# Two-layer transformer on one core: P*V of the first half in two double blocks a step, twelve buffers of weights, outputs a position later

## The edit

- Layer 0: blocks 0 and 1 of P*V are issued together at position 9, blocks 2 and 3 together at position 2 of the next step, right behind the Gram matmuls. Before, the blocks stood at positions 6, 10, 14 and 2. Layer 1 keeps positions 5, 8, 11 and 2.
- The ring of buffers for the softmax weights has 12 entries and not 8, and its index counts on over batches and layers.
- The transpose of the output, its way back, the output projection, the projection of V and the update stand a position later; the projection up and its update a position earlier, and some steps of the experts' normalization move.

```diff
--- before.py
+++ after.py
@@ -133,15 +133,19 @@
                         self.b_chunks += [(region, ab, kt, range(2), 0), (region, ab, kt, range(2, 4), 0)]
                 self.block_last.append(len(self.b_chunks) - 1)
         self.NA, self.NBC, self.NK = len(self.a_chunks), len(self.b_chunks), len(self.block_last)
+
+        self.weighed_at = {5: (0,), 8: (1,), 11: (2,)} if causal else {9: (0, 1)}
+        self.weighed_late = (3,) if causal else (2, 3)
         self.block_of = [next(k for k in range(self.NK) if self.block_last[k] >= c) for c in range(self.NBC)]
         self.sig = Signals(lambda nm: sem(f"a{index}_{nm}"), causal)
 
-    def probs_at(self, n, c):
-
-        return (n * self.NBC + c) % NP
-
-
-NP = 8
+    def probs_at(self, b, c):
+
+        before = sum(NB * layer.NBC for layer in self.layers[:self.index])
+        return (before + b * self.NBC + c) % NP
+
+
+NP = 12
 E, HE, R = 8, 32, 64
 GW = HE + P + 1
 FIRST_STEP, LAST_STEP = -5, 2 * NB + 4
@@ -149,16 +153,16 @@
 
 
 AT = (
-    dict(F_GRAM=2, TX=1, LAST_PV=2, F_TX=3, QK=4, TMAX=5, F_LOSS=5, TOUT=7, F_UP=8, TBACK=10,
-         F_H=11, Y=12, V=13, F_DOWN=15, PV_AFTER=3, M_KR=None, M_TX=None, M_V=None,
-         STATS=2, F_MOMENTS=3, CENTRE=4, COSINES=6, ROPE_SUM=7, F_EXPERT=6, DIVIDE=8, F_UPDATE=9,
-         F_STATS=10, F_BIAS=12, UPDATE=13, F_CENTRE=14,
+    dict(F_GRAM=2, TX=1, LAST_PV=2, F_TX=3, QK=4, TMAX=5, F_LOSS=5, TOUT=8, F_UP=7, TBACK=11,
+         F_H=11, Y=13, V=14, F_DOWN=15, M_KR=None, M_TX=None, M_V=None,
+         STATS=2, F_MOMENTS=3, CENTRE=4, COSINES=6, ROPE_SUM=7, F_EXPERT=6, DIVIDE=9, F_UPDATE=8,
+         F_STATS=2, F_BIAS=12, UPDATE=14, F_CENTRE=10,
          M_MIXED=None, M_GATE=None, M_CENTRE=None, M_STATS=None,
-         F_HID=0, MOVE_X=2, OUT=3, F_MOVE_X=4, MOVE_Q=5, MOVE_K=6, SWAP=5, MOVE_MAX=6, ROUND1=7, ROUND2=9, MOVE_BACK=10,
-         F_RELU=13, MOVE_V=14, M_ACT=None, M_SQUARE=None, M_MOVE_X=None,
-         SPLIT=0, RSTD=3, BIAS=5, SINES=6, REST1=8, REST2=10, F_RSTD=12, M_RSTD=None, M_DELTA=None),
+         F_HID=0, MOVE_X=2, OUT=3, F_MOVE_X=4, MOVE_Q=5, MOVE_K=6, SWAP=5, MOVE_MAX=6, ROUND1=7, ROUND2=9, MOVE_BACK=11,
+         F_RELU=13, MOVE_V=15, M_ACT=None, M_SQUARE=None, M_MOVE_X=None,
+         SPLIT=0, RSTD=3, BIAS=5, SINES=6, REST1=8, REST2=10, F_RSTD=4, M_RSTD=None, M_DELTA=None),
     dict(TX=0, F_DOWN=1, F_GRAM=1, F_TX=2, M_V=1, LAST_PV=2, QK=3, F_LOSS=3, V=4, TOUT=6, TMAX=6, F_UP=7, M_TX=8,
-         TBACK=9, M_KR=9, F_H=10, Y=11, PV_AFTER=3,
+         TBACK=9, M_KR=9, F_H=10, Y=11,
          STATS=0, F_STATS=1, M_CENTRE=1, M_STATS=2, F_MOMENTS=2, M_GATE=3, M_MIXED=4, F_EXPERT=4, COSINES=5,
          F_CENTRE=6, DIVIDE=7, ROPE_SUM=8, F_UPDATE=8, CENTRE=9, F_BIAS=11, UPDATE=11,
          M_SQUARE=0, MOVE_X=1, F_HID=2, OUT=3, F_MOVE_X=3, SWAP=4, MOVE_Q=4, MOVE_K=4, MOVE_V=5, MOVE_MAX=7,
@@ -378,7 +382,7 @@
                 pool.wait_ge(sig.exp_done, it.count(it.layer.NBC, c + 1))
                 pool.sem_inc(apart, 1)
                 n = len(groups)
-                tile = probs[:, it.layer.probs_at(it.n, c), :].rearrange("p (g q) -> p g q", g=n)[:, :, 0:P]
+                tile = probs[:, it.layer.probs_at(it.b, c), :].rearrange("p (g q) -> p g q", g=n)[:, :, 0:P]
                 nc.gpsimd.affine_select(out=tile, in_=tile, compare_op=ALU.is_ge, fill=0.0, base=0,
                                         pattern=[[0, n], [1, P]], channel_multiplier=-1)\
                     .then_inc(sig.probs_ready, 1)
@@ -496,7 +500,7 @@
                     last = it.before(1)
                     k = last.layer.block_of[c - NP + last.layer.NBC]
                     act.wait_ge(last.layer.sig.pv_done, last.count(last.layer.NK, k + 1))
-                nc.scalar.activation(probs[:, layer.probs_at(it.n, c), :], bank_b[c % 2][:, :], ACT.Exp)\
+                nc.scalar.activation(probs[:, layer.probs_at(it.b, c), :], bank_b[c % 2][:, :], ACT.Exp)\
                     .then_inc(sig.exp_done, 1)
 
             def move_x(it):
@@ -957,7 +961,7 @@
                         mm = nc.tensor.matmul(
                             bank_o[32 * j:32 * j + 32, region * T + q0:(region + 1) * T],
                             vpad[:, it.n % 2, kt, h * 32:(h + 1) * 32],
-                            probs[:, layer.probs_at(it.n, c), i * nq:(i + 1) * nq],
+                            probs[:, layer.probs_at(it.b, c), i * nq:(i + 1) * nq],
                             start=(ab == 0 and kt == 0), stop=(ab == 1 and kt == NT - 1))
                 mm.then_inc(sig.pv_done, 1)
 
@@ -1204,11 +1208,11 @@
                     if p == at["F_GRAM"] and S.ffn(-4):
                         f_gram(S.ffn(-4))
                     if p == at["LAST_PV"] and done:
-                        weigh(done, done.layer.NK - 1)
+                        for k in done.layer.weighed_late:
+                            weigh(done, k)
                     if it:
-                        for k in range(it.layer.NK - 1):
-                            if p == it.layer.block_last[k] + at["PV_AFTER"]:
-                                weigh(it, k)
+                        for k in it.layer.weighed_at.get(p, ()):
+                            weigh(it, k)
                     if p == at["F_TX"] and S.ffn(-3):
                         f_transpose_x(S.ffn(-3), S)
                     if p == at["QK"] and head:
```

## The program it belongs to

```python
def attention(x, w_qkv, w_out, causal):        # 16 heads of 8
    q, k, v = split(x @ w_qkv)
    att = einsum('bhqd,bhkd->bhqk', q, k) / sqrt(8)     # layer 1: masked above the diagonal
    out = einsum('bhqk,bhkd->bhqd', softmax(att), v)
    return out @ w_out

x = L0_attn_x                                            # (32, 256, 128) float32
x = x + attention0(layernorm(x))                         # with biases
x = x + experts(layernorm(x))      # base + the adapter of the expert (of 8) with the least loss
x = x + attention1(layernorm(x))                         # causal, with rotary embedding
x = x + mix(layernorm(x))          # sigmoid(r) * (relu(k)**2 @ W_v), r and k of x and x shifted
```

## Baseline

| what | value |
|---|---|
| median of the runs | 1217.83 us |
| the profiled execution, its span | 1223.59 us, 1221.9 us |
| TensorE busy, whole span | 1141.4 us (93%) |
| VectorE, ScalarE, GpSimd busy | 79%, 67%, 49% |
| 300 to 600 us: TensorE busy | 299.55 of 300 us, granted clock 1.00 |
| 300 to 600 us: VectorE, ScalarE busy | 246.33 us, 217.65 us |
| 900 to 1160 us: TensorE busy | 252.30 of 260 us |
| a group of two score matmuls, start to start (308.24 to 308.46 us) | 0.22 us |
| a maximum of a chunk, start to start when back to back (319.60 to 320.20 us) | 0.60 us |

### Its profile

How to read it: one execution, slowest core, us unless ns; L and a number is a source line. 1 busy time by engine, 2 the same in 40 slices (tenths; PEclk the granted TensorE clock), 3 DMA queues, 4 the chain that set the end, 5 groups by cost and what they waited for, 6 DMA issues and landing times. The chain is left out here.

```text
span 1221.9 us, 37377 instructions
## 1 busy us (share of the span) xinstructions
PE 1141.4 (93%) x13196; PEld 817.5 (67%) x13196; DVE 962.4 (79%) x2399; ACT 815.8 (67%) x1794; POOL 598.4 (49%) x1131
## 2 busy tenths in 40 slices
PE   1599999999999999999999898999999999999985
PEld 1256676767777767677666666777777777777664
DVE  3478878888888788888886767888888899888853
ACT  1158777777777777777676655777777777777671
POOL 3333323323323333233233556777878777777661
PEclk9999999999999999999999989999999999999996
DMA  7545444343343434433434234444454555444400
GB/s 224 138 105 127 105 101 101 86 114 90 92 115 84 100 98 94 109 92 90 111 71 116 65 78 100 113 113 115 111 122 108 124 123 124 120 114 107 98 12 22
DMA packets 107356, 126.21 MB, mean 103 GB/s; under 512 B 15361, under 2 KB 95906, under 8 KB 97826
## 3 DMA queue, kind: packets, MB, share of 16 engines
q1 hardware_dynamic: 104352, 118.31, 40.3%
q10 hardware_dynamic: 2818, 5.51, 1.5%
HBM read 84.46 MB, written 37.75 MB: 100 GB/s over the span
## 5 line engine op out<-in xcount | busy, mean ns | idle before, releaser
L499 ACT ACTIVATE probs<-b 128x512 f32<-128x512 f32 x896 | 529.8, 597 | 306.0 <-PE b L934 302.7
L679 DVE TENSOR_REDUCE negmax<-a 128x2 f32<-128x512 f32 (+1 forms) x896 | 601.3, 682 | 145.2 <-PE a L913 139.9
L913 PE MATMUL a<-kstack,qstack 72*128 72x256 bf16 (+1 forms) x2048 | 354.6, 265 | 15.7 <-DMA kstack<-parts_scratch 12.1
L934 PE MATMUL b<-qstack,kstack 75*128 75x256 bf16 (+1 forms) x2048 | 345.1, 260 | 2.4 <-DMA qstack<-maxT 1.2
L913 PEld LDWEIGHTS a<-kstack,qstack 72*128 72x128 bf16 x2048 | 174.5, 99 | 126.5 <-DVE negmax L679 49.2
L957 PE MATMUL o<-probs,vpad 128*32 128x256 f32 (+1 forms) x4096 | 247.4, 359 | 0.3
L382 POOL TENSOR_SCALAR_AFFINE_SELECT probs<-probs 128x256 f32<-128x256 f32 (+1 forms) x384 | 189.1, 498 | 98.6 <-ACT probs L499 96.4
L934 PEld LDWEIGHTS b<-qstack,kstack 75*128 75x128 bf16 x2048 | 182.7, 98 | 28.4 <-ACT probs L499 4.1
L957 PEld LDWEIGHTS o<-probs,vpad 128*32 128x32 f32 x4096 | 109.5, 109 | 79.4 <-issue 16.4
L393 POOL TENSOR_TENSOR resid<-qk,parts 128x512 f32<-128x512 f32 x64 | 73.8, 1154 | 100.2 <-ACT parts L546 99.9
L910 PE MATMUL a<-mask,ident_bf 128*128 128x256 bf16 (+1 forms) x384 | 119.9, 312 | 1.2 <-DMA kstack<-parts_scratch 0.6
(11 more groups left out here) (134 smaller groups left out, 1730.5 us busy)
## 6 DMA issues: line engine op xcount, KB each, us to landing
qstack<-parts_scratch SPq DMA_DIRECT2D x192, 192.0 KB
kstack<-parts_scratch SPq DMA_DIRECT2D x192, 192.0 KB
parts_scratch<-parts SPq DMA_DIRECT2D x64, 384.0 KB, 2.6
parts_scratch<-parts SPq DMA_DIRECT2D x64, 128.0 KB, 2.5
out_dram<-x_sb SPq DMA_DIRECT2D x32, 128.0 KB, 7.1
qstack<-maxT SPq DMA_DIRECT2D x64, 24.0 KB
w_late<-in_w_late_dram ACTq DMA_DIRECT2D x1, 1345.0 KB, 20.3
f_down<-in_wa_down_dram SPq DMA_DIRECT2D x32, 32.0 KB
```

The lines of the kernel that those rows point to most:

```text
L499: nc.scalar.activation(probs[:, layer.probs_at(it.n, c), :], bank_b[c % 2][:, :], ACT.Exp)\
L679: nc.vector.tensor_reduce(out=negmax[:, it.n % 2, qt, heads[0]:heads[-1] + 1], in_=bank_a[c % 2][:, :].rearrange("p (h k) -> p h k", k=key ...
L913: mm = nc.tensor.matmul(ps[:, i * keys:(i + 1) * keys], qstack[0:KROWS, it.n, h * T + qt * P:h * T + qt * P + P], kstack[0:KROWS, it.n, h ...
L934: mm = nc.tensor.matmul(bank_b[c % 2][:, i * nq:(i + 1) * nq], kstack[0:KROWS + MROWS, it.n, h * T + kt * P:h * T + kt * P + P], qstack[0: ...
```

## Timing with the edit

New time over old: 1.0227, so slower.

The changed kernel takes 1249.95 us (median of 6 runs, 1244.17 to 1257.4) against 1219.63 us (6 runs, 1215.09 to 1230.99): ratio 1.0227, 95% interval 1.0187 to 1.0267. It is slower, clear of the noise, and above the 1243 us that the range of the prediction allowed; whether it is slower by over 2% stays open, as the interval holds 2%. The ratio is estimated from all runs and is not the quotient of the two medians, which is 1.0249 and lies in the interval. The profiled executions have spans of 1245.5 us and 1221.9 us.

What follows compares the result with a forecast made beforehand. TensorE was taken to set the first half's time, busy 299.55 of 300 us. A step's -0.48 + 0.40 + 0.35 = +0.27 us, times 32, gave +8.6 us: 1226 us, 1204 to 1243 with 8 chances in 10.

Steps and rivals of the forecast that it cites:

- The switches: First half, P*V on TensorE: two stretches fewer, each 0.10 us going in and 0.14 coming out, give back 0.48 us a step.
- The wait of the projection up: First half, position 7: TensorE waits 0.40 us a step for the loss that VectorE copies after the maximum of position 6.
- The wake-up: At the projection up, after VectorE's copy of the loss ends: TensorE needs some 0.1 us to wake.
- The wait of the projection down: First half, position 15: TensorE waits for the update, now at position 14; 0.35 us a step taken of 0.50.
- The sum from the rows: From score group 12 to the projection down: VectorE needs 3.24 us, TensorE 2.74 us, a wait of 0.50 us.
- all but the steady steps: Only the first half's step was counted, +0.27 us times 32, +8.6 us; for the second half nothing was counted.
- The other side: First half: both waits fall into time TensorE already lost, switches saved in full, 1203 us; no chance of its own given.
- The ring of 12 buffers: In the second half only the buffers grow, and nothing was counted for it.

Runs made afterwards that it cites:

- both waits taken out: Changed kernel, double blocks kept, with projection up and its update, output projection, projection of V, its move and the update each put back a position: 1226.19 us, ratio 1.0009.

## Afterwards

### Why the prediction was right in direction and wrong in size

The prediction said: two switches of P*V fewer give back 0.48 us a step; the projection up will wait 0.40 us for the loss, the projection down for the update, of whose 0.50 us it counted 0.35; in sum +0.27 us a step, times 32, 1226 us, at most 1243. The kernel took 1249.95 us against 1219.63 us. (The projections up and down are the experts' matmuls at positions 7 and 15. The update is VectorE's addition of a projected output to x; a score group is the two score matmuls of A or B at one position, 0.22 us of TensorE.)

**The main cause.** Grouping P*V takes TensorE's own work away from positions 6, 10 and 14, and under that work the results of VectorE and ScalarE became ready. With P*V grouped and all other work at its old positions, a step of the first half was 19.45 us long instead of 18.76 (ratio 1.0204). In the changed kernel, single blocks in place of the double ones brought the step from 19.35 back to 18.89 us. The other moves of the change are worth +0.13 us a step with single blocks and -0.10 us with double ones. So the grouping costs 0.46 to 0.69 us a step, net of the switches it saves; the moved outputs are not the cause by themselves. They decide which instruction waits: with the double blocks and all other work at its old place, it was the transpose of the output, for a move on ScalarE, 0.76 us.

**The switches: right.** The single blocks held TensorE for 1.00, 1.00, 1.00 and 0.98 us, the double ones for 1.86 and 1.84 us; with two entries of 0.09 us less, 0.46 us a step are saved against 0.48 forecast, and 0.06 us more in the way back of the output, which stood right behind a block before (0.28 us, now 0.22). The Trainium skill says in TensorEngine Tiling (Array Packing), Key Properties, that changing the tiling mode drains TensorE. By that rule each stretch of 32-column tiles costs something on the way in and out, and the trace agrees: 0.09 us in, 0.14 us out.

**The wait of the projection up: right in place, a little small.** It waited 0.44 us and lost 0.07 us more in its first matmuls, 0.51 against 0.40 forecast. The wake-up that the prediction put at 0.1 us is 0.15 us, at both waits.

**The wait of the projection down: the term that was mis-sized.** The sum from the rows was 0.50 us, and the prediction cut it to 0.35 on the thought that VectorE might enter that stretch ahead. It does not: it stands idle for want of scores for 0.84 us ahead of position 10 and 0.17 us ahead of position 12, and begins the maximum of position 12 0.42 us after TensorE has begun the scores (309.60 to 310.02 us), as the sum had it. The sum also left out the wake-up at this wait, 0.15 us, which the prediction had counted at the first one. The loss there is 0.48 us at the projection down and 0.15 us at score group 15 before it, 0.63 us: the 0.50 and the wake-up. Together the waits cost 1.14 us a step and not 0.75; less 0.52 us for the switches, and 0.03 us that the projection down is shorter behind its wait, this gives the +0.59 us measured, where +0.27 was forecast. Over 26 steady steps that difference is 8.3 us, of some 15 us by which the span grew more than forecast.

**What is left out: all but the steady steps.** The span grew by 23.6 us, 15.5 us of it in the 26 steps from batch 0 to batch 26. The prediction multiplied its step by 32 and counted nothing else; this is the other step that failed. From batch 26 to 33, where the pipeline passes from layer 0 to layer 1, 6.6 us more were lost. There VectorE's work for the rotary embedding (the cosines, at 633.66 us, for which it stands idle 0.38 us until ScalarE is done) comes ahead of the copy of the loss, which begins at 634.27 us, and the wait of the projection up is 1.35 us. The same wait one step earlier, of 1.34 us, leaves the matmuls at full speed; behind this one they run at half:

```profile
614.14 0.46 PE L1157 MATMUL mt<-w_late,f_xnT 128*128 128x128 f32 x2 [1.34 <-DVE f_negloss L805]
...
614.66 0.39 PE L1157 MATMUL mt<-w_late,f_xnT 128*128 128x128 f32 x2
...
632.83 0.38 PE L938 MATMUL b<-qstack,kstack 75*128 75x256 bf16 x2
634.56 0.77 PE L1157 MATMUL mt<-w_late,f_xnT 128*128 128x128 f32 x2 [1.35 <-DVE f_negloss L805]
...
635.55 0.63 PE L1157 MATMUL mt<-w_late,f_xnT 128*128 128x128 f32 x2
```

The table of stretches of the changed kernel, behind the one wait and around the other; the third number from the end is the granted clock:

```profile
614.00:622.00 8.00, 7.86 (x81) 6.18 (x82) 6.91 (x17) 5.06 (x10) 2.66 (x3) 1.00 0.21 60
628.00:636.00 8.00, 6.65 (x67) 4.95 (x59) 5.88 (x19) 5.05 (x11) 2.92 (x5) 0.88 0.32 68
636.00:640.00 4.00, 4.00 (x27) 2.69 (x30) 2.38 (x6) 2.02 (x4) 1.16 (x1) 0.50 0.07 14
```

The clock falls to its lower level, 1.2 GHz, and the step lasts 23.49 us at a mean clock of 0.85, where before it lasted 19.71 us at 1.00. That is 3.8 us more, where the three steps around it lost 0.7 to 0.8 us each, so about 3 us of it are the clock's. The Trainium skill says in TensorE: Matmul & The Clock Gate, Part 1, that the throttled state is the default and activity releases it; the trace agrees so far as this fall came behind a wait, but the equal wait 20 us earlier left the clock at 1.00, and so did two of 1.34 us in the kernel that groups P*V and leaves all other work at its old place. With the double blocks kept and both waits taken out, the clock fell in this stage all the same, in a step of 23.06 us. So the wait is not shown to be the cause of the fall.

The 4.25 us by which batch 0 is late come largely from half speed too; this is read from the rows, as the table of stretches gives a granted clock of 1.00 there: at 83.18 us a double block still takes 3.64 us, where later ones take 1.93, and full speed comes at about 88 us, while before it came at 79 us and a P*V at 80.01 us already took its 1.07 us. The same work reaches 79 us in both within 0.1 us. With the projection up back at position 8, full speed came at 79 us and batch 0 was late by 0.82 us only, though that projection has not begun by then; with both moves back it was 0.56 us early. So this part is not tied to a cause here, and chance in the one execution is not excluded.

**The other side did not come.** As the strongest way to be wrong, the prediction named a kernel whose waits cost nothing and whose saving is kept in full, 1203 us. With both waits taken out and the double blocks kept, the step is 18.74 us, not 18.3: the scores themselves then wait for VectorE, 0.28 us at position 8 and 0.15 us at position 15. The saving on the switches was real, and was given back at the two banks of A. That kernel's ratio is 1.0009 (0.9972 to 1.0047).

The ring of 12 buffers, added to the kernel before, changed nothing (ratio 0.9991, 0.9954 to 1.0028; a step of 18.76 us), as forecast.

### What to carry to other kernels

Where one engine is busy all the time and issues in order, its own work between a request and its use is what hides the other engines. Before grouping such work to save switches, take each instruction that stood behind it, and compare the work left on the busy engine with the round of the others (here 0.43 us to start, 0.60 us a maximum, 0.15 us to wake; 1.18 us for two positions that offer 0.89 us). Take such a sum at its full value, with the wake-up at each wait, and look at the stretches where the pipeline changes its mix: here the same wait was 1.35 us there instead of 0.44.

### What the hardware showed

- A wait of TensorE of 1.35 us was followed by matmuls at half speed (0.63 us for a pair that takes 0.39) and a stretch of 4 us at clock 0.50; a wait of 1.34 us one step earlier in the same execution was followed by pairs of 0.39 us and a clock of 1.00. The length of the last wait does not tell whether the clock falls.
- Going from full-width matmuls into a block of P*V in 32 columns cost 0.09 us, and coming out 0.14 us; two blocks back to back have each once.
- A kernel with equal steady steps can lose by the clock. The one with both waits removed was 0.12 us ahead of before at batch 26 and 8.10 us behind at batch 36. Between 600 and 800 us its granted clock was 0.93, before 0.97; by an estimate from these two, 0.04 of 200 us, the clock accounts for some 8 us. These are single executions; the medians of the two kernels do not differ (ratio 1.0009). The table of stretches of the kernel before:

```profile
600.00:800.00 200.00, 190.49 (x2321) 137.06 (x2319) 149.33 (x384) 129.97 (x280) 104.17 (x200) 0.97 0.39 92
```

The same of the kernel with both waits removed:

```profile
600.00:800.00 200.00, 189.41 (x2231) 136.19 (x2230) 143.39 (x369) 123.33 (x266) 95.93 (x185) 0.93 0.37 89
```

How the clock's dips are spread over that stretch was not tested; only that some came there in every kernel profiled, the one before too.
